# Attention block with group norm: order of the first weights, of the first jobs and of the sums, and scaling of x on GpSimd

## The diff under test

- SyncE starts the weight loads when the first of its own two pieces of x has landed (a quarter of image zero) and no more when both have, and loads the whole of image one right behind the weights, ahead of the copies of the first q and k.
- ScalarE rounds wq and wk, then x, then wv; wo is rounded behind the first value job.
- The bias job leaves the prologue and stands in step 0; the whole job of the first two value tiles stands in the prologue, around the last norm jobs. wv is split behind the drain of the first q job.
- GpSimd scales the second half of x of image zero and all of image one (`scale_x`); VectorE scales only the first half of image zero.
- The statistics, aggregate, variance, gains and scaling of image one are at earlier steps, and the sums at odd steps; a few norm jobs and one output job move with them.

```diff
--- before.py
+++ after.py
@@ -73,37 +73,37 @@
 
 
 PROLOGUE = [
-    (6, ("mean",)), (7, ("var",)), (3, ("bias",)), (0, ("q", 0, 0, 1)), (1, ("k", 0, 0, 1)), (4, ("k", 1, 0, 1)),
+    (6, ("mean",)), (7, ("var",)), (0, ("q", 0, 0, 1)), (1, ("k", 0, 0, 1)), (4, ("k", 1, 0, 1)),
     (2, ("norm", "q", 0, 0, 1)), (5, ("q", 1, 0, 1)), (3, ("norm", "k", 0, 0, 1)), (2, ("norm", "k", 1, 0, 1)),
-    (3, ("norm", "q", 1, 0, 1)), (7, ("bound", 0, 1)),
+    (3, ("norm", "q", 1, 0, 1)), (6, ("v", 0, 1)), (7, ("bound", 0, 1)),
 ]
 
 PROLOGUE_DRAINS = [
-    ("mean",), ("var",), ("bias",), ("q", 0, 0, 1), ("k", 0, 0, 1), ("norm", "q", 0, 0, 1), ("norm", "k", 0, 0, 1),
+    ("mean",), ("var",), ("q", 0, 0, 1), ("k", 0, 0, 1), ("norm", "q", 0, 0, 1), ("norm", "k", 0, 0, 1),
     ("norm", "k", 1, 0, 1), ("norm", "q", 1, 0, 1), ("bound", 0, 1), ("k", 1, 0, 1), ("q", 1, 0, 1),
 ]
 
 FIRST_JOBS = [
-    (0, 6, ("v", 0, 0)), (0, 7, ("v", 1, 0)), (1, 6, ("v", 2, 0)), (2, 7, ("v", 3, 0)), (3, 6, ("q", 0, 1, 0)),
-    (5, 6, ("k", 1, 1, 0)), (6, 7, ("norm", "q", 0, 1, 0)), (7, 6, ("k", 0, 1, 0)), (7, 7, ("mean",)),
-    (8, 7, ("norm", "k", 1, 1, 0)), (9, 6, ("q", 1, 1, 0)), (9, 7, ("var",)), (10, 7, ("sums", 1)),
-    (11, 7, ("norm", "k", 0, 1, 0)), (12, 7, ("norm", "q", 1, 1, 0)), (13, 7, ("bound", 1, 0)),
-    (17, 6, ("q", 0, 0, 1)), (18, 7, ("sums", 2)), (19, 6, ("k", 1, 0, 1)), (20, 7, ("norm", "q", 0, 0, 1)),
+    (0, 7, ("v", 1, 0)), (0, 6, ("bias",)), (1, 6, ("v", 2, 0)), (2, 7, ("v", 3, 0)), (3, 6, ("q", 0, 1, 0)),
+    (3, 7, ("mean",)), (4, 7, ("var",)), (5, 6, ("k", 1, 1, 0)), (6, 7, ("norm", "q", 0, 1, 0)),
+    (7, 6, ("k", 0, 1, 0)), (8, 7, ("norm", "k", 1, 1, 0)), (9, 6, ("q", 1, 1, 0)), (9, 7, ("sums", 1)),
+    (10, 7, ("norm", "k", 0, 1, 0)), (12, 7, ("norm", "q", 1, 1, 0)), (13, 7, ("bound", 1, 0)),
+    (17, 6, ("q", 0, 0, 1)), (17, 7, ("sums", 2)), (19, 6, ("k", 1, 0, 1)), (20, 7, ("norm", "q", 0, 0, 1)),
     (21, 6, ("k", 0, 0, 1)), (22, 7, ("norm", "k", 1, 0, 1)), (23, 6, ("q", 1, 0, 1)),
-    (24, 7, ("norm", "k", 0, 0, 1)), (25, 6, ("v", 0, 1)), (25, 7, ("norm", "q", 1, 0, 1)), (26, 7, ("sums", 3)),
+    (24, 7, ("norm", "k", 0, 0, 1)), (25, 6, ("v", 0, 1)), (25, 7, ("sums", 3)), (26, 7, ("norm", "q", 1, 0, 1)),
     (27, 6, ("v", 1, 1)), (27, 7, ("bound", 0, 1)), (29, 6, ("v", 2, 1)), (31, 6, ("v", 3, 1)),
 ]
 SECOND_JOBS = [
-    (1, 6, ("q", 0, 1, 0)), (2, 7, ("sums", 0)), (3, 6, ("k", 1, 1, 0)), (4, 7, ("norm", "q", 0, 1, 0)),
+    (1, 6, ("q", 0, 1, 0)), (1, 7, ("sums", 0)), (3, 6, ("k", 1, 1, 0)), (4, 7, ("norm", "q", 0, 1, 0)),
     (5, 6, ("k", 0, 1, 0)), (6, 7, ("norm", "k", 1, 1, 0)), (7, 6, ("q", 1, 1, 0)), (8, 7, ("norm", "k", 0, 1, 0)),
-    (9, 6, ("out", 0, 0, 1)), (9, 7, ("norm", "q", 1, 1, 0)), (10, 7, ("sums", 1)), (11, 6, ("out", 1, 0, 1)),
-    (11, 7, ("bound", 1, 0)), (13, 6, ("out", 0, 1, 1)), (15, 6, ("out", 1, 1, 1)), (18, 7, ("sums", 2)),
-    (26, 7, ("sums", 3)), (29, 6, ("out", 0, 0, 0)), (30, 7, ("out", 1, 0, 0)),
+    (9, 6, ("out", 0, 0, 1)), (9, 7, ("sums", 1)), (10, 7, ("norm", "q", 1, 1, 0)), (11, 6, ("out", 1, 0, 1)),
+    (11, 7, ("bound", 1, 0)), (13, 7, ("out", 0, 1, 1)), (15, 6, ("out", 1, 1, 1)), (17, 7, ("sums", 2)),
+    (25, 7, ("sums", 3)), (29, 6, ("out", 0, 0, 0)), (30, 7, ("out", 1, 0, 0)),
 ]
 JOBS = [FIRST_JOBS, SECOND_JOBS]
 
 
-STATS_STEPS, AGGREGATE_STEP, RSTD_STEP, GAINS_STEP, X_STEPS = (3, 4, 5, 6), 7, 11, 12, (13, 14, 15, 16)
+STATS_STEPS, AGGREGATE_STEP, RSTD_STEP, GAINS_STEP, X_STEPS = (1, 1, 2, 2), 3, 5, 6, (11, 12, 13, 14)
 
 
 BOUND_LINKS = 6
@@ -188,7 +188,8 @@
 
 def values_until(bd, step):
 
-    return MB // 2 * bd.b + len([j for s, _, j in bd.jobs if s <= step and j[0] == "v"])
+    return 1 + sum(j[0] == "v" for i in range(bd.b) for _, _, j in JOBS[i]) + \
+        sum(j[0] == "v" for s, _, j in bd.jobs if s <= step)
 
 
 def group_number(bd, g, nxt):
@@ -331,15 +332,15 @@
 
             for t in range(CT):
                 sp.dma_start(xs[:, 0, t, 0:HALF], x[0, P * t:P * t + P, 0:HALF]).then_inc(x_first[t][0], 16)
-            sp.wait_ge(x_first[CT - 1][0], 16)
+            sp.wait_ge(x_first[0][0], 16)
             for n, w in (("q", wqT), ("k", wkT), ("v", wvT), ("o", woT)):
                 sp.dma_start(raw[n], w.rearrange("(t p) o -> p t o", p=P)).then_inc(w_loaded[n], 16)
             sp.dma_start(head_sb[:, :], heads).then_inc(heads_loaded, 16)
+            sp.dma_start(xs[:, 1], x[1].rearrange("(t p) n -> p t n", p=P)).then_inc(x_loaded, 16)
 
             sp.wait_ge(rows_set, 2)
             for kind, h in parts(0):
                 stack(Before, kind, h, 0, 1)
-            sp.dma_start(xs[:, 1], x[1].rearrange("(t p) n -> p t n", p=P)).then_inc(x_loaded, 16)
             load_shift(0, 0)
             sp.wait_ge(rows_set, 4)
             for bd in BODIES:
@@ -373,6 +374,16 @@
                 pool.wait_ge(job_drained, number)
                 nc.gpsimd.tensor_tensor(gn[:, RSTD, :], gn[:, VAR, :], gn[:, POWER, :], ALU.pow).then_inc(rstd_ready, 1)
 
+            def scale_x(b, i):
+
+                h, t = CHUNKS[i]
+                hs = slice(HALF * h, HALF * h + HALF)
+                pool.wait_ge(offset_ready, b + 1)
+                pool.wait_ge(x_split, len(CHUNKS) * b + i - 1)
+                pool.wait_ge(x_scaled, len(CHUNKS) * b + i)
+                nc.gpsimd.tensor_scalar(scaled[:, i % 2, :], xs[:, b, t, hs], gn[:, GAIN, t:t + 1],
+                                        gn[:, OFFSET, t:t + 1], ALU.mult, ALU.add).then_inc(x_scaled, 1)
+
             nc.gpsimd.memset(gn[:, POWER, :], -0.5).then_inc(gps_constants, 1)
             nc.gpsimd.memset(ident[:, :], 0.0).then_inc(gps_constants, 1)
             pool.wait_ge(gps_constants, 2)
@@ -381,6 +392,8 @@
             pool.wait_ge(gps_constants, 3)
             shift_rows_of(0)
             rstd(Before.drained(("var",)))
+            for i in range(CT, len(CHUNKS)):
+                scale_x(0, i)
             pool.wait_ge(x_split, len(CHUNKS))
             shift_rows_of(1)
             pool.wait_ge(bound_known, 1)
@@ -399,6 +412,8 @@
                                 pool.wait_ge(added_v, added(S - 1))
                             nc.gpsimd.tensor_tensor(acc_g[:, hs, :], probs[:, (T - 1) % RING, hs, :],
                                                     probs[:, T % RING, hs, :], ALU.add).then_inc(added_g, 1)
+                    if s in X_STEPS and not bd.last:
+                        scale_x(bd.b + 1, X_STEPS.index(s))
                     if s == RSTD_STEP and not bd.last:
                         rstd(bd.drained(("var",)))
 
@@ -464,10 +479,11 @@
             act.dma_start(vec[:, 0:6, :], vectors).then_inc(vec_loaded, 16)
             act.wait_ge(constants, 1)
             nc.scalar.activation(unread[:, :], ones[:, 0:1], ACT.Exp)
-            for n in "qkvo":
+            for n in "qk":
                 round_weight(n)
             for i in range(len(CHUNKS)):
                 round_x(0, i)
+            round_weight("v")
             firsts = [(job, p) for p, (_, job) in enumerate(PROLOGUE) if job[0] in ("q", "k")]
             for job, p in firsts[:2]:
                 round_part(Before, job, p)
@@ -476,6 +492,8 @@
             round_part(Before, *firsts[2])
             square_part(Before, *firsts[3])
             round_part(Before, *firsts[3])
+            copy_values(Before, ("v", 0, 1), Before.number(("v", 0, 1)) - 1)
+            round_weight("o")
 
             for bd in BODIES:
                 for s in range(STEPS):
@@ -499,7 +517,7 @@
                         elif T == RING - 1 and h == 0:
                             act.wait_ge(weights_split, 3)
                             act.wait_ge(wo_split, 1)
-                            act.wait_ge(job_filled, Before.number(("bias",)))
+                            act.wait_ge(job_filled, BODIES[0].number(("bias",)))
                         nc.scalar.activation(probs[:, T % RING, 2 * h:2 * h + 2, :], st[h][:, :, :], ACT.Exp,
                                              bias=neg_bound[:, g:g + 1], scale=SCALE).then_inc(exp_done, 1)
                     for p, job in bd.at(s - 1):
@@ -553,8 +571,6 @@
                 h, t = CHUNKS[i]
                 hs = slice(HALF * h, HALF * h + HALF)
                 dve.wait_ge(offset_ready, b + 1)
-                if len(CHUNKS) * b + i >= 2:
-                    dve.wait_ge(x_split, len(CHUNKS) * b + i - 1)
                 nc.vector.tensor_scalar(scaled[:, i % 2, :], xs[:, b, t, hs], gn[:, GAIN, t:t + 1],
                                         gn[:, OFFSET, t:t + 1], ALU.mult, ALU.add).then_inc(x_scaled, 1)
 
@@ -717,23 +733,20 @@
                 statistics(0, i)
             aggregate(0)
             for job in PROLOGUE_DRAINS:
-                if job == ("bound", 0, 1):
-                    split_weight("v")
                 drain(Before, job, Before.number(job) - 1)
                 if job == ("var",):
                     split_weight("q")
```

(39 more changed lines are left out.)

## The program it belongs to

```python
def _group_norm(x, scale, bias):                      # 8 groups of 32 channels
    B, Cc, H, W = x.shape
    xg = x.reshape(B, GROUPS, Cc // GROUPS, H, W)
    mean = xg.mean(axis=(2, 3, 4), keepdims=True)
    var = xg.var(axis=(2, 3, 4), keepdims=True)
    xg = (xg - mean) * jax.lax.rsqrt(var + EPS)
    return xg.reshape(B, Cc, H, W) * scale[None, :, None, None] + bias[None, :, None, None]

# x (16, 256, 32, 32) f32, N = 1024 positions, 8 heads of d = 32 channels
xn = _group_norm(x, gn_scale, gn_bias).reshape(B, Cc, N)
q = jnp.einsum('oc,bcn->bon', wq, xn) + bq[None, :, None]
k = jnp.einsum('oc,bcn->bon', wk, xn) + bk[None, :, None]
v = jnp.einsum('oc,bcn->bon', wv, xn) + bv[None, :, None]
q, k, v = (a.reshape(B, NUM_HEADS, d, N) for a in (q, k, v))
attn = jnp.einsum('bhcn,bhcm->bhnm', q, k) * (1.0 / jnp.sqrt(jnp.float32(d)))
attn = jax.nn.softmax(attn, axis=-1)
out = jnp.einsum('bhnm,bhcm->bhcn', attn, v).reshape(B, Cc, N)
out = jnp.einsum('oc,bcn->bon', wo, out) + bo[None, :, None]
return x + out.reshape(B, Cc, H, W)
```

## Where the time went without the edit

| what | value |
|---|---|
| time, median of 3 (lowest, highest) | 231.16 us (231.13, 231.39) |
| the profiled execution | 230.66 us |
| its span on the slowest core (core 5) | 228.9 us |
| spans of the 8 cores | 227.2 to 228.9 us |
| busy: TensorE (PE) | 203.2 us, 89% |
| busy: VectorE (DVE) | 175.5 us, 77% |
| busy: ScalarE (ACT) | 165.9 us, 72% |
| busy: GpSimd (POOL) | 55.7 us, 24% |
| engines on the chain that ended last | PE 49%, DVE 26%, issue 11%, ACT 7%, DMA 5% |

### One profiled run, no edit

The page is one execution under the profiler, slowest core; times in us unless marked ns, Lnnn a source line. Parts: engine busy times, 40 slices in busy tenths (PEclk is TensorE's granted clock), DMA queues, the critical chain, the costliest instruction groups (busy, mean ns, idle before and its releaser), DMA issues.

```text
span 228.9 us, 3288 instructions; the slowest of 8 cores (227.2 to 228.9 us)
## 1 busy us (share of the span) xinstructions
PE 203.2 (89%) x1200; PEld 106.5 (47%) x1200; DVE 175.5 (77%) x222; ACT 165.9 (72%) x182; POOL 55.7 (24%) x30
## 2 busy tenths in 40 slices
PE   0159589999995999999999999999999999999993
PEld 0157476755532353455565555555544333334532
DVE  0586420699779999999289958999699469879984
ACT  2096248698896996889778888997667978977530
POOL 8517525200360026000800052004300530043000
PEclk9999758999999999999999999999999999999999
DMA  5624547033330002333100013342011200000022
GB/s 129 167 76 160 208 165 205 3 139 137 140 137 1 3 0 92 140 137 139 46 3 3 0 48 115 140 159 96 3 39 55 92 0 0 4 0 0 3 92 92
DMA packets 10260, 18.12 MB, mean 79 GB/s; under 512 B 1280, under 2 KB 2304, under 8 KB 10240
## 3 DMA queue, kind: packets, MB, share of 16 engines
q1 hardware_dynamic: 9808, 17.33, 21.8%
q10 hardware_dynamic: 432, 0.53, 0.6%
HBM read 3.18 MB, written 2.10 MB: 23 GB/s over the span
## 4 chain that ended last, share of the span: by engine, by line
PE 49%; DVE 26%; issue 11%; ACT 7%; DMA 5%; DVEq 1%; SPq 1%; ACTq 0%
DVE acc_v L713 15%; PE st L930 15%; PE po L943 14%; PE pj L780 8%; ACT probs L503 6%; PE pj L842 3%; DMA xs<-x 3%; PE pj L876 3%; DMA probs<-woT 2%; PE st L876 2%; DVE scaled L558 2%; PE po L876 1%; PE po L842 1%; PE pj L988 1%; DVE part_l L667 1%
## 5 line engine op out<-in xcount | busy, mean ns | idle before, releaser
L503 ACT ACTIVATE probs<-st,neg_bound 128x1024 f32<-128x1024 f32 x128 | 135.8, 1115 | 35.1 <-PE st L930 28.8
L713 DVE TENSOR_TENSOR acc_v<-acc_v,probs 128x2048 f32<-128x2048 f32 x35 | 80.0, 2285 | 2.1 <-ACT probs L503 0.5
L930 PE MATMUL st<-qs,ks 128*128 128x512 f32 x252 | 77.8, 423 | 1.3 <-ACT probs L503 0.6
L400 POOL TENSOR_TENSOR acc_g<-probs 128x1024 f32<-128x1024 f32 x16 | 38.3, 2414 | 138.7 <-DVE acc_v L713 76.2
L943 PE MATMUL po<-probs,v 128*32 128x512 f32 x512 | 63.4, 600 | 0.0
L930 PEld LDWEIGHTS st<-qs,ks 128*128 128x128 f32 x252 | 42.3, 190 | 41.1 <-ACT probs L503 27.5
L943 PEld LDWEIGHTS po<-probs,v 128*32 128x32 f32 x512 | 12.5, 108 | 28.9 <-issue 28.6
L713 DVE TENSOR_TENSOR acc_v<-acc_g,probs 128x2048 f32<-128x2048 f32 x8 | 18.3, 2286 | 0.3 <-POOL acc_g L400 0.3
L532 DVE BATCH_NORM_STATS2 bn<-xs 128x6 f32<-128x512 f32 x8 | 5.3, 686 | 15.3 <-DMA xs<-x 15.3
L631 DVE STREAM_TRANSPOSE scratch<-pj 128x512 f32<-128x512 f32 x7 | 5.0, 716 | 14.4 <-PE pj L842 14.4
L667 DVE SCALAR_TENSOR_TENSOR part_l<-pj,vec,part_h 128x512 fp32r<-128x512 f32 x12 | 9.0, 747 | 3.9 <-ACT part_h L419 3.9
(11 more groups left out here) (143 smaller groups left out, 197.7 us busy)
## 6 DMA issues: line engine op xcount, KB each, us to landing
qs<-part_h SPq DMA_DIRECT2D x16, 256.0 KB, 2.7
ks<-part_h SPq DMA_DIRECT2D x12, 256.0 KB, 2.5
qs<-part_l SPq DMA_DIRECT2D x8, 256.0 KB, 2.5
ks<-part_l SPq DMA_DIRECT2D x6, 256.0 KB, 2.4
out<-xs SPq DMA_DIRECT2D x3, 512.0 KB, 2.8
ks<-oh SPq DMA_DIRECT2D x4, 256.0 KB, 3.2
xs<-x SPq DMA_DIRECT2D x1, 1024.0 KB, 7.3
xs<-x SPq DMA_DIRECT2D x2, 256.0 KB, 5.7
```

The lines of the kernel that those rows point to most:

```text
L400: nc.gpsimd.tensor_tensor(acc_g[:, hs, :], probs[:, (T - 1) % RING, hs, :], probs[:, T % RING, hs, :], ALU.add).then_inc(added_g, 1)
L503: nc.scalar.activation(probs[:, T % RING, 2 * h:2 * h + 2, :], st[h][:, :, :], ACT.Exp, bias=neg_bound[:, g:g + 1], scale=SCALE).then_inc( ...
L713: nc.vector.tensor_tensor(acc_v[:, :, :], before[:, :, :], probs[:, T % RING, :, :], ALU.add).then_inc(added_v, 1)
L930: ins = nc.tensor.matmul(st[e][:, j, :], ks[:, g, 2 * e + j, P * m:P * m + P], qs[:, g, 2 * e + j, HALF * h:HALF * h + HALF], start=True, ...
```

## A guess before measuring

Up to the first exponential one chain through all engines bounds, later VectorE (70 to 97 us) and TensorE (41 to 70 us). 3.3 + 0.6 + 2.8 = 6.7 us; 231.2 - 6.7 = 224.5 us, range 222.3 to 227.3.

## On the chip

Run time went down by 2.5%.

The kernel after takes 225.53 us (median of 4, 225.30 to 225.73), the kernel before 231.23 us on the same chip (231.13 to 231.39): 5.7 us less, a ratio of 0.9752 with a 95% interval of 0.9733 to 0.9771. The forecast was 224.5 us.

What follows compares the result with a forecast made beforehand.

Steps and rivals of the forecast that it cites:

- The start: Up to the first exponential: bias and the wv split leave the chain through all engines, 3.3 us gained.
- The second half: Behind the norms: 1.46 and 1.42 us go, about 0.75 stays, 2.1 us gained; 0.4 may be given back.
- The clock: Half-clock stretch, 30 to 35 us: a value tile less, a bias job more, shorter idle gap ahead, 0.6 us gained.
- VectorE relieved of scaling image one: From 41 to 97 us: VectorE loses 4.2 us of scaling, TensorE then bounds, 2.8 us gained.
- The sums in odd steps: Sums jobs moved to odd steps: counted as nothing.
- The way to the other side: Earlier sums make TensorE wait for VectorE's last addition, seven times about 1 us; x delays: 232 us; slower 0.04.

Runs made afterwards that it cites:

- the new start alone: Kernel before with only the changed loads, roundings, prologue, bias in step 0 and GpSimd scaling half of image zero: 229.18 us, ratio 0.9876.

## Afterwards

### Why the total was right and its terms were not

The kernel became 5.7 us faster (231.23 to 225.53); forecast were 6.7, to 224.5 us. No single part did it: the causes are a prologue that frees TensorE of the bias job and of the wait for the split of wv, group norm operations of image one that no longer run beside GpSimd's additions, and sums that TensorE does one step earlier. On the slowest core the 5.3 us gained up to step 62 are: 1.3 us from the start (2.26 at the first exponential, less 0.97 in steps 0 and 1), 2.3 us in steps 2 to 22 of image zero from the earlier preparation of image one (and, for 1.05 us of it, the odd sums together with it), and 1.6 us from the odd sums alone in steps 40 to 48. The terms, one by one:

**The start, 3.3 us forecast, 2.26 measured on the slowest core, 2.5 in the mean of the eight: right mechanism, too large.** The forecast let the first q job begin at 13.9 us, 1.6 us earlier, once the bias job was out of its way. It began at 14.79, against 15.48. The step that failed left out ScalarE: the offsets of the norm are known near 13.8 us, but ScalarE must still round a quarter of x, 0.73 us each, and the q job waited for it (TensorE idle for 3.02 us, released by ScalarE's `xh`). Of these 0.69 us only 0.34 were left at the end of the norms (24.09 for 24.43). Two things in the timeline account for it: the second matmul waited another 0.35 us for the second rounded quarter, and in both kernels the first matmuls of the q and k jobs run at 0.42 us each until about 18.5 us and at 0.23 us after it, so a job that starts earlier does more of its work at the slow pace. The second half was well sized: from the norms to the bound it took 1.05 us for 2.88, a gain of 1.83 where 2.1 less 0.4 were counted. With the new start alone the kernel took 229.18 us (ratio 0.9876) and carried its lead of 1.9 us at step 2 to step 62 within 0.04 us.

**The clock, 0.6 us forecast, 0.97 us lost: wrong.** The forecast took a value tile out of the half-clock stretch behind the first exponential and put the bias job in. It should have priced both: on the slowest core the bias job costs 1.70 us there, the value tile had taken 1.42. The forecast also took the idle gap ahead to be shorter. The gap of 1.46 us before the first value tile is gone, and in the kernel before the clock of the slowest core fell inside it, at 25.38 us; but the gap behind the first scores grew from 0.83 to 1.68 us. On six of eight cores no fall is left, and steps 0 and 1 take 5.90 to 5.95 us (before they took 5.7 to 5.8 us on five cores, and 8.0 on the three whose fall lasted 10 us). On the two others it came behind this gap and lasted 6.8 us, steps 0 and 1 take 8.95 us, and the slowest core sets the time. There the value job of step 1 ran mostly at half clock (2.01 us; 1.41 before, at full clock). With the bias job in step 2 the kernel took 224.73 us, and the reason is the fall, 3.4 us long in place of 6.8: on cores without a fall the way from step 0 to step 16 took 47.4 to 47.5 us wherever the job stood. Why the fall is shorter stays open.

**VectorE relieved of scaling image one, 2.8 us forecast, 2.3 measured: nearly the right size, for the wrong reason.** The step that failed is that taking the scaling off VectorE would do it. It does not matter: with the scaling given back to VectorE, at the new steps, the kernel took 225.67 us. What counts is what the operations of the old steps met there:

- In steps 16 to 22 the kernel before lost 1.26 us, because a split and a scaling fell beside GpSimd's additions of step 17 and took 2.81 and 2.60 us for 0.69 and 0.54. On one of the eight cores of the same execution the same operations came ahead of the addition, took 0.69 and 0.54 us, and the six steps took 18.23 us in place of 19.66. The Trainium skill, page "SBUF — State Buffer", section "SBUF: two separate sides", has a rule for this: VectorE and GpSimd share a port pair under an exclusive lock; VectorE needs it for an operation with two inputs in SBUF (against a GpSimd operation that reads SBUF) or in a mode with two ports, and whoever comes second waits for the whole instruction. By that rule, the trace roughly agrees: the scaling that started at 87.34 ended at 89.94, 0.28 us behind the end of GpSimd's addition at 89.66, where a scaling alone takes 0.54. Either of two cures gave it back: earlier steps with VectorE scaling (18.56 us in place of 19.66), or the old steps with GpSimd scaling (18.22, though one split still took 2.85 us).
- In steps 2 to 16 the 1.05 us go with a wait of TensorE for a bank of PSUM. Norm, mean, variance, bound and sums jobs share one bank, TensorE works in order, and VectorE reads the bank out between its additions of 2.28 us. With even sums a norm job waited 1.59 us in the kernel before, and 1.77 us in the kernel after with its sums put back. With odd sums and the variance job left at step 9, the sums job waited 1.73 us for the variance to be read out, in the kernel before with odd sums and in the kernel after with image one at its old steps. The kernels with both the earlier statistics and the odd sums are without this wait: 41.45 us, and 41.24 with VectorE scaling, against 42.35 to 42.50 in the kernel before and in the four variants that lack one of the two. (With the bias job moved into these steps they take 42.37 us without the wait, 0.95 of it for that job.) In the kernel after with even sums the wait was followed by 3.4 us at half clock, so that its 42.35 us are not the wait alone.

**The sums in odd steps, nothing forecast: the largest miss.** Put back to even steps they cost 2.2 us by the ratios (228.53 us, 0.9848 for 0.9752), and 2.9 us against the 225.67 us of the kernel with VectorE scaling, which has the odd sums and ran on the same chip; part of that is the half clock behind the wait in image zero, 70.05 to 73.46 us; alone on the kernel before they gave 1.5 us (ratio 0.9935, 0.9916 to 0.9955). In an even step TensorE does the scores, 16 products with v (1.85 us) and only then the sums; in the odd step before it the sums come ahead of these. The timeline of the kernel before, steps 41 to 44, shows products, sums, VectorE's first step of the inverse, its first addition of the section, and the exponentials of step 44:

```profile
158.95 1.92 PE L943 MATMUL po<-probs,v 128*32 128x512 f32 x16
160.69 1.04 PE L842 MATMUL pj<-acc_v,ones 128*32 128x512 f32 x8
...
161.80 0.72 DVE L631 STREAM_TRANSPOSE scratch<-pj 128x512 f32<-128x512 f32 x1 [1.82 <-PE pj L842]
...
164.95 2.12 ACT L503 ACTIVATE probs<-st,neg_bound 128x1024 f32<-128x1024 f32 x2 [0.39 <-PE st L930]
...
165.39 2.28 DVE L713 TENSOR_TENSOR acc_v<-acc_g,probs 128x2048 f32<-128x2048 f32 x1
```

and the same work in the kernel after:

```profile
153.74 1.07 PE L850 MATMUL pj<-acc_v,ones 128*32 128x512 f32 x8
...
154.87 0.72 DVE L647 STREAM_TRANSPOSE scratch<-pj 128x512 f32<-128x512 f32 x1 [0.28 <-PE pj L850]
...
155.86 1.92 PE L951 MATMUL po<-probs,v 128*32 128x512 f32 x16
...
159.50 2.29 DVE L729 TENSOR_TENSOR acc_v<-acc_g,probs 128x2048 f32<-128x2048 f32 x1
...
161.05 2.12 ACT L521 ACTIVATE probs<-st,neg_bound 128x1024 f32<-128x1024 f32 x2 [0.39 <-PE st L938]
```

Before, VectorE idles 1.82 us for the sums and starts its first addition 0.44 us behind the exponentials of step 44; after, it idles 0.28 us and starts 1.55 us ahead of them. The tiles lie in a ring of 5, and an exponential may not overwrite one that is not yet added up, so a late VectorE holds the steps up. The chain that ended last in the kernel before runs from these sums through the inverse and the addition at 165.39 to the one at 169.36, in the kernel after through TensorE alone from 77 to 177 us. Steps 40 to 48 took 24.4 us in all three traced kernels with even sums and 22.7 to 22.8 in all five with odd ones.

**The way to the other side** was forecast as sums that make TensorE wait about 1 us seven times, to end at 232 us. That step failed too: the wait exists, 1.73 us, but once, and only where the variance job stands in the same step; it is gone in the kernel after. The load of image one behind the weights cost the start little: the statistics began at 6.46 us, 6.09 before.

The total came near in part by luck: a start and a clock term that were 2.6 us too high were set off in part by 1.6 us of the sums in image one, on which nothing had been counted.

### What to carry to other kernels

Price a moved job by where it stands in the order of an engine, not by its length: whoever feeds the next engine goes ahead of long work that nobody waits for yet, and a short job on a shared bank costs as much as its reader is late. Before work is moved to another engine, look whether it is slow because of its amount or because of what runs beside it; here another step did the same as another engine. When an engine's work is started earlier, check the engines in front of it one by one for the next release, and look at all cores: here moving a job out of the half-clock stretch gained nothing on cores at full clock, and 1.5 us on the slowest, because the stretch became shorter.

### What the hardware showed that was not expected

- **The half-clock stretch differs from core to core in one launch, and the slowest core is one that has it.** The cores of the profiled execution after, with their mean granted clock:

```profile
core 0: 221.3 us, clock 1.000
...
core 4: 223.1 us, clock 0.983
core 5: 223.7 us, clock 0.983
core 6: 219.8 us, clock 0.999
...
```

  On cores 4 and 5 the clock fell to its level of 1.2 GHz (granted 0.50) from about 28 to 35 us, on the other six it stayed at 2.4 GHz until the last microseconds. From step 0 to step 2 core 5 took 8.95 us, core 0 took 5.90 (28.47 to 34.37). Both had come to it alike: TensorE was idle for 1.68 us on core 5 and 1.69 on core 0 behind the scores of step 0. The lead of core 0 at step 2, 2.37 us, is there at the end (221.3 and 223.7 us). Before, the clock fell on all eight cores, on core 5 from 25 to 35 us and on core 0 from 27 to 31. The Trainium skill, page "TensorE: Matmul & The Clock Gate", Part 1, says that the throttled state is the default and that activity lifts it. A fall behind an idle gap agrees with that; that six cores had the same gap and no fall shows that the gap alone does not decide it.
- **A wait for a bank can cost twice.** In the kernel after with even sums TensorE stood for 1.77 us, and the clock of every core then fell to 0.50 for 3.4 or 6.8 us. In the kernel after with the old steps the same happened behind a wait of 1.73 us on four cores: they took 43.6 to 43.7 us for steps 2 to 16, the four others 42.4 to 42.5.
- **Ahead of the first record of the clock a window prints 1.00.** From 14 to 18 us the windows of both kernels show 1.00, but matmuls of 512 columns follow each other at 0.42 us there and at 0.23 us from about 18.5 us on. The trace's first record of the clock on this core is at 18.29 us (18.55 before), so the 1.00 ahead of it is no measurement, and the pace of the matmuls is the better witness.
- **GpSimd is held up by VectorE as well.** Its scaling of 128 x 512 elements took 0.8 to 1.2 us on its own, 2.68 us beside one of VectorE's additions, and 5.32 us in the run with the old steps; its power of 2 elements per partition took 2.81 us at 47.55 us, where VectorE began an addition 0.04 us earlier, and 1.01 us in the prologue.
